# Order of the K and V products, their copies and the q rotation in a cross-attention loop

### Which function is being tuned?

```python
def xattn(x, context, mask, Wq, bq, Wkv, bkv, Wo, bo):      # H = 16 heads of hd = 32
    q = x @ Wq + bq
    k, v = jnp.split(context @ Wkv + bkv, 2, axis=-1)
    q, k, v = ...                                           # to (B, H, L, hd)
    q = _larope(q, Lq)                                      # rotation by cos and sin of the position
    k = _larope(k, Lk)
    scores = jnp.einsum('bhqd,bhkd->bhqk', q, k) * SCALE
    scores = jnp.where(mask[:, None, None, :], scores, -jnp.inf)
    out = jnp.einsum('bhqk,bhkd->bhqd', jax.nn.softmax(scores, axis=-1), v)
    return out.transpose(0, 2, 1, 3).reshape(B, Lq, H * hd) @ Wo + bo

x = x + xattn(_layernorm(x), ctx, mask, ...)
x = x + self_attention(_layernorm(x), ...)
x = x + experts(_layernorm(x), ...)
```

### What does the change do?

Batch 1 makes V plainly too, and Strassen starts with batch 2 (`PLAIN = 2`); the sums of the weight blocks start once the first scores are done. `kcos` is computed in two halves. On TensorE the third K product moves ahead of the transposition of the probabilities and the fourth ahead of the third and seventh V products; `diagonals_spread` moves ahead of the fourth V product. ScalarE copies the third K product ahead of the probabilities and the fourth behind them, and applies the layernorm behind both. The q bias stays at j = 2 and the rotation moves to j = 3 on VectorE, ahead of the second kcos half and the V sums; its cosine product now uses `xn` and its sine product a buffer of its own in place of parts of `pr`. The context differences come first in GpSimd's body. The mask bias has one buffer in place of two.

```diff
+PLAIN = 2
-            mb = [sb(f"mb{i}", [P, LK]) for i in range(2)]
+            mb = sb("mb", [P, LK])
-            qcos, qsin = (pr[:].rearrange("p g n -> p (g n)")[:, i * D:(i + 1) * D] for i in range(2))
+            qsin = sb("qsin", [P, D])
+            def plain_v_bank(b, u):
+                return proj[(1 + u if b == 0 else 2 - 2 * u)][:]
 # GpSimd
                 def wv_sums():
                     pool.wait_ge(s_wklo, WV_PARTS + 4)
+                    pool.wait_ge(s_sc, 1)
-                wv_sums()
-                ctx_sums(1, 1)
                 def body(t, last=False):
-                        if b > 0:
+                        begin = b == 0
+                        if begin:
+                            wv_sums()
+                        elif not (last and j >= BT - 2):
+                            ctx_sums(b + 2, j)
+                        if not begin:
                             o_bias(b - 1)
                         if more:
                             k_sin(b + 1, 0)
                         diagonals(b)
                         if j == 0:
                             ln_pool(pool, t + 1)
                             ln_shift(t + 1)
-                        if not (last and j >= BT - 2):
-                            ctx_sums(b + 2, j)
                         if more:
                             k_sin(b + 1, 1)
+                        if begin:
+                            ctx_sums(b + 2, j)
 # ScalarE
                 def ctx_hi_at(t, j2):
-                        act.wait_ge(s_vp1, product_of(b - 2, V_4))
+                        act.wait_ge(s_vp1, 2 * (b - 1) if at_start(b - 2, PLAIN) else product_of(b - 2, V_3))
                 def mask_bias(b, j):
-                    if not at_start(b, 2):
-                        act.wait_ge(s_sm, (b - 1) * G)
+                    if not at_start(b):
+                        act.wait_ge(s_sm, b * G)
...
-                        if begin:
-                            wv_sums_hi()
-                            ctx_sums_hi(1)
...
+                        if more:
+                            k_evac(b + 1, 2)
                         for g in range(G):
                             pt_evac(b, g)
+                        if more:
+                            k_evac(b + 1, 3)
                         if j == 0:
                             ln_apply(t + 1, x[:, 0 if last else t + 1, :])
-                        if more:
-                            k_evac(b + 1, 2)
-                            k_evac(b + 1, 3)
                         if begin:
-                            v_fifth_evac(b + 1, j + 1)
-                            v_sum_evac(b + 1, j + 1)
+                            wv_sums_hi()
                             ctx_hi_at(t, j + 2)
 # VectorE
-                def k_cos(b):
-                    dve.wait_ge(s_kev, (b + 1) * 4)
+                def k_cos(b, half):
+                    dve.wait_ge(s_kev, b * 4 + 2 * half + 2)
-                    dve.tensor_tensor(kcos[:], kb[:], cosk, ALU.mult).then_inc(s_kcos, 1)
+                    part = slice(2 * half, 2 * half + 2)
+                    dve.tensor_tensor(kcos[:, part, :], kb[:, part, :], cosk[:, part, :], ALU.mult).then_inc(s_kcos, 1)
...
                         if j == 0:
                             ln_stats(t + 1, x[:, 0 if last else t + 1, :])
-                        if not (last and j >= BT - 2):
+                        if more:
+                            k_cos(b + 1, 0)
+                        if begin:
+                            plain_v_evac(b + 1, 0)
+                        if not begin and not (last and j >= BT - 2):
                             ctx_lo(b + 2, j)
...
+                        if j == 3 and not last:
+                            q_rope(t + 1)
+                        if more:
+                            k_cos(b + 1, 1)
                         if begin:
-                            k_cos(b + 1)
+                            wv_sums_lo()
+                            plain_v_evac(b + 1, 1)
                             v_last()
-                            v_12(b + 1, j + 1)
-                            v_22(b + 1, j + 1)
+                            ctx_lo(b + 2, j)
                         elif more:
                             v_12(b + 1, j + 1)
                             v_22(b + 1, j + 1)
-                            k_cos(b + 1)
...
                         if j == 2 and not last:
-                            q_rope(t + 1)
+                            q_bias(t + 1)
 # TensorE
                         scores(b, j)
-                        if more:
+                        if begin:
+                            k_product(b + 1, j + 1, 0)
+                            k_product(b + 1, j + 1, 1)
+                            plain_v_product(b + 1, 0, 0)
+                            plain_v_product(b + 1, 0, 1)
+                            k_product(b + 1, j + 1, 2)
+                            probs_transposed(b)
+                            k_product(b + 1, j + 1, 3)
+                            v_last_product()
+                            plain_v_product(b + 1, 1, 0)
+                            plain_v_product(b + 1, 1, 1)
+                        elif more:
                             v_first_two(b + 1, j + 1)
                             k_product(b + 1, j + 1, 0)
                             k_product(b + 1, j + 1, 1)
-                            if not begin:
-                                v_next_two(b + 1)
+                            v_next_two(b + 1)
+                            k_product(b + 1, j + 1, 2)
+                            probs_transposed(b)
+                            k_product(b + 1, j + 1, 3)
+                            v_third_and_seventh(b + 1, j + 1)
                         else:
                             self_product(0)
-                        probs_transposed(b)
-                        if more:
-                            k_product(b + 1, j + 1, 2)
-                            if not begin:
-                                v_third_and_seventh(b + 1, j + 1)
-                            k_product(b + 1, j + 1, 3)
-                        else:
+                            probs_transposed(b)
                             self_product(1)
...
+                        diagonals_spread(b)
                         if more and not begin:
                             v_fourth(b + 1)
-                        diagonals_spread(b)
                         attend(b, j)
-                        if begin:
-                            v_fourth(b + 1)
```

More of the change, by code:

```diff
@@ L261, in perceiver, with sums_of @@
                 "neg_mean_rstd_done"))
-            L_DIFF, L_HI, L_LO, L_PRODUCT, L_COPY, L_SUM = range(1, 7)
+            L_HI, L_LO, L_PRODUCT, L_COPY, L_SUM = range(1, 6)
             def product_of(b, k):
-                return 2 + 7 * (b - 1) + k
+                return 2 * PLAIN + 7 * (b - PLAIN) + k
+            def sums_of(b, k=3):
+                return WV_SUMS + 3 * (b - PLAIN) + k
             def copy_of(b, k):
-                return 4 * (b - 1) + k
+                return 4 * (b - PLAIN) + k
             def sum_of(b, k):
-                return 2 + 3 * (b - 1) + k
+                return 2 * PLAIN + 3 * (b - PLAIN) + k
             WV_PARTS = 2 * KC - 1
@@ L349, in step @@
                         sp.wait_ge(s_clo, b + 1)
-                        if b > 0:
-                            sp.wait_ge(s_tr, WV_SUMS + 3 * b)
+                        if b >= PLAIN:
+                            sp.wait_ge(s_tr, sums_of(b))
                         ctx(b + 2, j)
@@ L401, in ctx_sums @@
                     pool.wait_ge(s_ctx[j % 2], (b // 2 + 1) * 16)
-                    if b > 1:
-                        pool.wait_ge(s_tlo, b - 1)
+                    if b > PLAIN:
+                        pool.wait_ge(s_tlo, b - PLAIN)
                     pool.tensor_tensor(traw[:, T1:T3 + 1, :, :], raw[:, :, P:2 * P].rearrange("p (i c) n -> p i c n", i=2),
                                        raw[:, 0:2, 0:2 * P].rearrange("p c (h n) -> p h c n", h=2), ALU.subtract).then_inc(s_tr, 1)
-                    pool.wait_ge(s_tr, WV_SUMS + 3 * b - 2)
+                    pool.wait_ge(s_tr, sums_of(b, 1))
                     pool.tensor_tensor(traw[:, T2, :, :], ctx_block(raw, 1, 1), traw[:, T1, :, :], ALU.subtract).then_inc(s_tr, 1)
-                    pool.wait_ge(s_tr, WV_SUMS + 3 * b - 1)
+                    pool.wait_ge(s_tr, sums_of(b, 2))
                     pool.tensor_tensor(traw[:, T4, :, :], ctx_block(raw, 1, 0), traw[:, T2, :, :], ALU.subtract).then_inc(s_tr, 1)
@@ L490, in k_evac @@
                     if m == 0 and not at_start(b):
-                        act.wait_ge(s_kcos, b)
+                        act.wait_ge(s_kcos, 2 * b)
                         act.wait_ge(s_ksin, 2 * b)
@@ L554, in ctx_sums_hi @@
                 def ctx_sums_hi(b):
-                    act.wait_ge(s_tr, WV_SUMS + 3 * b)
```

(100 more changed lines are left out.)

31 lines of the change are left out of this document (8 added, 23 removed).

### What does the profiler show before the change?

The page is one execution under the profiler, slowest core; times in us unless marked ns, Lnnn a source line. Parts: engine busy times, 40 slices in busy tenths (PEclk is TensorE's granted clock), DMA queues, the critical chain, the costliest instruction groups (busy, mean ns, idle before and its releaser), DMA issues. The chain is left out here.

```text
span 814.6 us, 23413 instructions
## 1 busy us (share of the span) xinstructions
PE 753.7 (93%) x9644; PEld 664.5 (82%) x9645; DVE 497.0 (61%) x1180; ACT 421.5 (52%) x983; POOL 379.5 (47%) x369
## 2 busy tenths in 40 slices
PE   8688989999999998999999999899989999789997
PEld 7578988898988998899888899888767777668884
DVE  6847655655565565565556556465788989932236
ACT  6255555465554655546556465565457666223330
POOL 1536565545754556554575455553132332045740
PEclk9899999999999999999999999999999999869999
DMA  8403011110020001101002000021382335834548
GB/s 301 178 28 131 28 34 49 33 34 28 28 61 28 28 29 34 53 28 35 28 28 60 28 28 28 28 105 34 132 341 118 136 138 197 314 117 162 186 143 309
DMA packets 23174, 77.96 MB, mean 96 GB/s; under 512 B 3328, under 2 KB 4736, under 8 KB 20128
## 3 DMA queue, kind: packets, MB, share of 16 engines
q1 hardware_dynamic: 19392, 64.45, 22.3%
q0 software_dynamic: 3680, 12.06, 4.5%
HBM read 57.89 MB, written 18.61 MB: 94 GB/s over the span
## 5 line engine op out<-in xcount | busy, mean ns | idle before, releaser
L163 PE MATMUL bank<-chi,wparts 128*128 128x258 f32 x496 | 145.4, 293 | 18.9 <-ACT kb L494 15.6
L385 POOL TENSOR_TENSOR ksin<-kb,const 128x516 f32<-128x516 f32 x64 | 109.2, 1707 | 78.1 <-ACT kb L494 78.1
L165 PE MATMUL bank<-chi,wparts 128*128 128x258 f32 x496 | 140.8, 284 | 0.0
L164 PE MATMUL bank<-clo,wparts 128*128 128x258 f32 x496 | 140.4, 283 | 0.0
L163 PEld LDWEIGHTS bank<-chi,wparts 128*128 128x128 f32 x496 | 94.3, 190 | 22.7 <-ACT kb L494 17.6
L494 ACT ACTIVATE kb<-bank,bias_cols 128x258 f32<-128x258 f32 x126 | 59.8, 475 | 100.0 <-PE bank L165 99.6
L164 PEld LDWEIGHTS bank<-clo,wparts 128*128 128x128 f32 x496 | 94.6, 191 | 0.0
L165 PEld LDWEIGHTS bank<-chi,wparts 128*128 128x128 f32 x496 | 94.3, 190 | 0.0
L414 POOL TENSOR_TENSOR onorm<-onorm,bias_cols 128x128 f32<-128x128 f32 x32 | 12.8, 399 | 166.3 <-DVE onorm L800 166.3
L733 DVE TENSOR_TENSOR kcos<-kb,const 128x1032 f32<-128x1032 f32 x32 | 39.9, 1247 | 58.4 <-ACT kb L494 58.4
L499 ACT ACTIVATE pr<-pr,nmax 128x257 f32<-128x257 f32 x128 | 63.6, 501 | 9.0 <-DVE nmax L771 9.0
(11 more groups left out here) (381 smaller groups left out, 2213.5 us busy)
## 6 DMA issues: line engine op xcount, KB each, us to landing
craw<-ctx_t_dram SPq DMA_DIRECT2D x32, 516.0 KB, 3.5
expert_lo<-weights_dram SPq DMA_DIRECT2D x8, 1024.0 KB, 11.9
expert_hi_scratch<-wraw SPq DMA_DIRECT2D x16, 512.0 KB, 2.6
wparts<-expert_hi_scratch SPq DMA_DIRECT2D x8, 1024.0 KB, 8.7
wraw<-weights_dram SPq DMA_DIRECT2D x7, 1024.0 KB, 5.6
expert_lo<-ffn_out_scratch SPq DMA_DIRECT2D x16, 256.0 KB, 5.3
x<-x_dram SPq DMA_DIRECT2D x8, 256.0 KB, 7.6
ffn_xn_scratch<-xn SPq DMA_DIRECT2D x8, 256.0 KB, 2.1
```

What stands on the lines that cost most here:

```text
L163: pe.matmul(psum, ahi(c), bhi(c), start=(c == 0), stop=False)
L164: pe.matmul(psum, ahi(c), blo(c), start=False, stop=False)
L165: last = pe.matmul(psum, alo(c), bhi(c), start=False, stop=(c == chunks - 1))
L385: pool.tensor_tensor(ksin[:, part, :], kb[:, part, :], sink[:, part, :], ALU.mult).then_inc(s_ksin, 1)
```

### What were the times without the change?

| | |
|---|---|
| median of 3 runs | 820.52 us (820.0 to 822.2) |
| profiled execution, its own time | 816.4 us |
| profiled execution, span | 814.6 us, 23413 instructions |
| busy PE, PEld | 753.7 us (93%), 664.5 us (82%) |
| busy DVE, ACT, POOL | 497.0 us (61%), 421.5 us (52%), 379.5 us (47%) |
| granted TensorE clock, mean | 0.983 |

### What was predicted before the run?

TensorE was taken to set the loop's pace, busy 94.29 of 100 us, so at most about 5.7 us in a hundred could return. The sum 820.5 - 22 + 9 - 2 + 1 = 806.5 us gave 806 us, range 796 to 815.

### Faster or slower?

Faster: a run takes 3.3% less time than it did.

The kernel after takes 793.38 us (median of 4 runs, 791.47 to 795.88) against 820.7 us for the kernel before; the ratio is 0.9667, with a 95% interval of 0.9631 to 0.9702.

A forecast was written before the change was run, and what follows sets the result against it.

The forecast's parts named there:

- The waits of the loop: Cross-attention loop: TensorE's waits for the second half of ksin and for K copies go almost entirely, minus 22 us.
- The rotation at j = 3: VectorE, ahead of q transposes: TensorE waits about 1 us in each of 7 tiles, tenths for V sums elsewhere; plus 9 us.
- The opening: Batch 1 without Strassen: six more matmuls, well under 1 us, but no waits on the weight sums; minus 2 us.
- The end of the program: Work behind the loop: untouched, with 1 us allowed as lost at the seam; plus 1 us.
- The strongest way to the other side: Loop: rotation delays transposes, kcos half and V sums 3.5 us a tile, V sums 0.7 us elsewhere; 40 us, near 822.

### Why the forecast had the direction right and the size wrong

**The main cause of the outcome.** The 27 us come from idle time of TensorE in two places. In the opening, V of batch 1 made plainly, the weight sums held back on GpSimd and the new order within batch 0 are worth about 12 us: with only these the kernel took 808.8 us against 820.15 us. In the loop, the waits of a K product for the copy of the one before and of the scores for ksin are gone, 18.8 us between 100 and 500 us, and a new wait of the q transposes of 1.7 us a tile, 10.2 us in the same stretch, takes part of that back: about 15 us remain.

**The waits of the loop, forecast minus 22 us: right in mechanism, too small.** The forecast took the waits for the K copy and for ksin to vanish, and the trace after has neither between 100 and 500 us. Their worth without the new place of the rotation is the step from the kernel with the opening alone, 808.8 us, to the kernel after with the rotation put back, 779.98 us: 29 us. Behind the K copies alone, the layernorm apply took the kernel from 821.72 to 806.39 us; part of these 15.3 us may lie in the opening. With kcos in two halves alone it took 812.49 us against 820.15, and the wait of the scores for ksin fell from 9.6 to 3.0 us. The forecast credited the ksin part to the earlier K product and to the differences moved off GpSimd's path; it did not see the halves, which on their own do two thirds of it. Read from the traces, batches 4 to 28 took 406.6 us before, 395.8 us with the layernorm apply moved, 400.2 us with kcos in halves, and 386.8 us in the kernel after with the rotation put back: 17.2 us by the two alone of 19.8 us. What the other reorderings contribute was not tried one by one.

**The rotation at j = 3, forecast plus 9 us with the V sums: right in kind, too small.** The forecast was about 1 us of wait a tile, and a few tenths at other batches for V sums. The trace has 1.7 us a tile, almost nothing for the V sums, and stretches at half clock behind some of the waits. With the rotation put back to j = 2 and all else kept the kernel took 779.98 us, so this part of the change costs 13.4 us. One reason for 1.7 us: ksin's second half falls into the rotation and one of its operations takes 1.30 us instead of 0.41. These two misses, 7 us one way and 4 us the other, largely cancel, which is luck: the loop as a whole came out near its forecast though neither of its terms did.

**The opening, forecast minus 2 us: this step failed.** The prediction treated batch 1 as six more matmuls against a few waits on the weight sums. The first 60 us of the trace before show two causes that it passed over. First, the q transposes wait 6.5 us for the first rotation, whose VectorE operations take 1.37 to 1.48 us beside GpSimd's sums and 0.42 us without them; with the sums started at once in the kernel after, the first masking came 5.5 us later and the time rose by 3.4 us to 796.78 us. Second, two K copies in batch 0 stand behind ScalarE's split of the weight sums and behind the layernorm apply, 4.8 us of waits. Together that is 10.3 us of waiting gone, where the masking of batch 1 comes 10.6 us earlier. The second cause is read from the traces; no run parts the plain V of batch 1 from the new order within batch 0. With 12 us in this term in place of 2, the same sum gives 796.5 us, just inside the range.

**The end of the program, forecast plus 1 us: about right.** The output product behind the loop starts 22.1 us earlier in the trace after (556.34 against 578.47 us) and the span ends 20.5 us earlier, so 1.6 us are lost there; a wait for a gathered load is 1.6 us longer there, 2.1 us before and 3.7 us after.

**The strongest way to the other side** was that the rotation would delay transposes, kcos and V sums by 3.5 us a tile and V sums 0.7 us in other batches. The transposes waited 1.7 us, half of that, and between 100 and 500 us TensorE had no wait for the V sums among those listed. The time named for this way was also mis-added: 40 us in place of the 9 in the same sum give about 838 us and not 822.

### What carries over to other kernels?

The steady loop is not the whole forecast: sum the idle time of the first and last stretches with the same care, since one opening of 60 us held about 12 of 27 us here. Where VectorE and GpSimd each have two-input fp32 operations in the same microsecond, read the durations of both and not only the waits; cut the longer one (worth about 8 us here) or move one out of the critical moment (3.4 us here). And when an operation is moved ahead of another consumer on a busy engine, test its old place as well: one such move here cost 13 us inside a change that gained 27.

### What did the runs show of the hardware?

VectorE and GpSimd took turns in these operations rather than share the time. A ksin operation takes 1.19 us by itself. The kernel before starts a 128x1032 kcos of 1.23 us at 309.03 us and ksin at 309.07 us, and ksin takes 2.24 us. With a 0.69 us half of kcos started 0.04 us earlier, ksin takes 1.72 us. Where ksin started first, by 0.01 us, it took 1.20 us and kcos 2.28 us. In each case the later one lasts about as long as both together. The rows of the kernel before, ksin by itself first:

```profile
302.46 1.19 POOL L385 TENSOR_TENSOR ksin<-kb,const 128x516 f32<-128x516 f32 x1 [1.03 <-ACT kb L494]
...
309.03 1.23 DVE L733 TENSOR_TENSOR kcos<-kb,const 128x1032 f32<-128x1032 f32 x1 [1.52 <-ACT kb L494]
309.07 2.24 POOL L385 TENSOR_TENSOR ksin<-kb,const 128x516 f32<-128x516 f32 x1 [0.45 <-ACT kb L494]
```

The Trainium skill, page "SBUF — State Buffer", section "Terms", says of the "shared port pair" that VectorE and GpSimd arbitrate for it, that it is "held for the full instruction", and that the loser is blocked meanwhile. These durations agree with it: 1.19 and 1.23 us for the one that starts first or alone, 2.28 and 2.24 us for the second.

A wait of 1.7 us inside a stream that is otherwise busy can be followed by TensorE at 1.2 GHz: the granted clock was 0.50 from 162 to 164 us and 1.00 again from 166 us, and it happened behind three of the six rotations between 100 and 500 us, though the wait was the same 1.7 us at all six. In the kernel with the weight sums started at once it happened behind one of seven. With the rotation at j = 2 no such stretch occurred between 60 and 660 us, and the mean clock of its executions was 0.986 to 0.990 against 0.980 to 0.984.

The page "TensorE: Matmul & The Clock Gate" of the Trainium skill, section "Part 1: The HAM clock gate", gives the two levels as 1.2 and 2.4 GHz. The granted clocks of 0.50 and 1.00 agree with that; the matmuls lie 0.21 and 0.12 us apart, a little less than a factor of two.
